# Gated linear attention ahead of a windowed-attention stack: outputs of heads 1 and 3 kept in exchanged halves of the tokens

### What does this kernel compute?

```python
# x: layernormed [B=2, T=1024, 128]; per head q,k,g: 32 wide, v: 64 wide
def step(S, inp):                       # one chunk of 64 tokens
    qb, kb, vb, bb = inp
    qg = qb * jnp.exp(bb) * scale
    kd = kb * jnp.exp(-bb)
    A = jnp.einsum('bhtd,bhsd->bhts', qg, kd)
    A = jnp.where(mask, A, 0.0)
    o = jnp.einsum('bhts,bhsv->bhtv', A, vb) + jnp.einsum('bhtd,bhdv->bhtv', qg, S)
    b_last = bb[:, :, -1:, :]
    kg = kb * jnp.exp(b_last - bb)
    S = S * jnp.exp(b_last[:, :, 0, :])[..., None] + jnp.einsum('bhtd,bhtv->bhdv', kg, vb)
    return (S, o)
...
o = o * jax.lax.rsqrt(jnp.mean(o * o, axis=-1, keepdims=True) + EPS) * rms_w
o = o.reshape(B, T, HEADS * HDV)
o = o * jax.nn.silu(x @ Wg)
return o @ Wo
```

### What does the change do?

For heads 1 and 3 the outputs and output gates of a sequence's second chunk lie in the lower half of the partitions, and above them, in the same columns, those of the other sequence's first chunk. `intra_outputs` thereby names all four quarters. The gates are projected from tokens shifted by 64, for which the transposed x gets 64 more columns (a second copy on ScalarE, `xwrap_ready`), and the columns of the gate weights, the rows of the out weights and the transposes of the outputs are put in the matching order. `project_vg` issues values and the gates of heads 0 and 2 in one product of 384 columns and the gates of heads 1 and 3 in one of 128, instead of one of 512.

```diff
+        XW = PW + CH
+        xn_t = sb("xn_t", 2 * XW)
...
-            sp.dma_start(wvg_sb[:, GV:2 * GV], Wg).then_inc(d["d_vg"], 16)
+            wgv = Wg.rearrange("k (a c e) -> k c a e", a=2, c=2)
+            for c in range(2):
+                sp.dma_start(wvg_sb[:, GV + c * P:GV + (c + 1) * P].rearrange("p (a e) -> p a e", a=2),
+                             wgv[:, c]).then_inc(d["d_vg"], 16)
...
+            def output_at(b, h, c):
+
+                if h % 2:
+                    return slice((1 - c) * CH, (2 - c) * CH), head_at(b if c else 1 - b, h)
+                return slice(c * CH, (c + 1) * CH), head_at(b, h)
+
             def mix_bank_read(beside=None):
 
-                for product, readers in (("x", ("xnt_ready",)), ...
+                for product, readers in (("x", ("xwrap_ready",)), ...
...
                 for b in range(B):
-                    at = (par * B + b) * P
-                    ins = mm(b_vg[b], xn_t[:, at:at + P], wvg_sb[:, :])
+                    at = par * XW + b * P
+                    mm(b_vg[b][:, 0:GV + P], xn_t[:, at:at + P], wvg_sb[:, 0:GV + P])
+                wait(pe, s["xwrap_ready"], t + 1)
+                for b in range(B):
+                    at = par * XW + b * P + CH
+                    ins = mm(b_vg[b][:, GV + P:2 * GV], xn_t[:, at:at + P], wvg_sb[:, GV + P:2 * GV])
                 ins.then_inc(s["vg_done"], 1)
...
# intra_outputs
-                            ins = mm(bank[6 + h % 2][r, at:at + GDV], a_t[r, a_at:a_at + CH], v_sb[r, v_at:v_at + GDV],
+                            q, o_at = output_at(b, h, c)
+                            ins = mm(bank[6 + h % 2][q, o_at:o_at + GDV], a_t[r, a_at:a_at + CH], v_sb[r, v_at:v_at + GDV],
...
# scores_beside_states and state_outputs
-                                ins = mm(bank[6 + hp][c * CH:(c + 1) * CH, head_at(b, h):head_at(b, h) + GDV],
+                                q, o_at = output_at(b, h, c)
+                                ins = mm(bank[6 + hp][q, o_at:o_at + GDV],
...
# copy_xn_t, on ScalarE
-                act.activation(xn_t[:, par * PW:(par + 1) * PW], b_xg, ACT.Copy).then_inc(s["xnt_ready"], 1)
+                act.activation(xn_t[:, par * XW:par * XW + PW], b_xg, ACT.Copy).then_inc(s["xnt_ready"], 1)
+                act.activation(xn_t[:, par * XW + PW:(par + 1) * XW], b_xg[:, 0:CH], ACT.Copy).then_inc(s["xwrap_ready"], 1)
```

More of the change, by code:

```diff
@@ L118, in build_program @@
         gate, og1, o_sq = z_t[:, 0:2 * VW], z_t[:, 2 * VW:3 * VW], z_t[:, 3 * VW:4 * VW]
-        xn, xn_t, qg, kd = (middle[:, 2 * D + i * 2 * PW:2 * D + (i + 1) * 2 * PW] for i in range(4))
+        xn, qg, kd = (middle[:, 2 * D + i * 2 * PW:2 * D + (i + 1) * 2 * PW] for i in (0, 2, 3))
+        XW = PW + CH
+        xn_t = sb("xn_t", 2 * XW)
         probs = sb("probs", 2 * AH * P)
@@ L184, in build_program @@
             "zero_state zero_scores zero_pool cast_consts col_consts w1t_done w1t_ready wgk_done wgk_ready wout_ready "
-            "x_stats x_aggr x_ln x_rstd xn_ready xt_done xnt_ready vg_done proj_done v_ready "
+            "x_stats x_aggr x_ln x_rstd xn_ready xt_done xnt_ready xwrap_ready vg_done proj_done v_ready "
             "gin_ready gexp_ready glog_ready gsig_ready gate_ready gk_done kabs_ready kexp_ready "
@@ L285, in _ @@
                              x[b, 2 * P:T, :].rearrange("(t p) d -> p t d", p=P)).then_inc(d["d_x2"], 16)
-            sp.dma_start(wout_sb[:, :].rearrange("p (c n) -> p c n", c=2),
-                         Wo.rearrange("(c p) n -> p c n", p=P)).then_inc(d["d_out_w"], 16)
+            for a in range(2):
+                sp.dma_start(wout_sb[a * GDV:(a + 1) * GDV, :].rearrange("p (c n) -> p c n", c=2),
+                             Wo[a * 2 * GDV:(a + 1) * 2 * GDV, :].rearrange("(c e) n -> e c n", c=2)
+                             ).then_inc(d["d_out_w"], 16)
             for h2 in range(P // GDV):
@@ L686, in _ @@
                                     "o", "wo", "z"), 0)
+            def output_at(b, h, c):
+                if h % 2:
+                    return slice((1 - c) * CH, (2 - c) * CH), head_at(b if c else 1 - b, h)
+                return slice(c * CH, (c + 1) * CH), head_at(b, h)
             def mix_bank_read(beside=None):
-                for product, readers in (("x", ("xnt_ready",)), ("gate", ("kabs_ready", "gmin_ready")), ("y", ("yn_ready",)),
+                for product, readers in (("x", ("xwrap_ready",)), ("gate", ("kabs_ready", "gmin_ready")), ("y", ("yn_ready",)),
                                          ("in", ("ht_ready",)), ("wo", ("mid_ready",)), ("z", ("z_ready",))):
@@ L717, in project_gate @@
                     pe.wait_ge(s["wgk_ready"], 1)
-                mm(b_xg, wgk_sb[:, :], xn_t[:, par * PW:(par + 1) * PW]).then_inc(s["gk_done"], 1)
+                mm(b_xg, wgk_sb[:, :], xn_t[:, par * XW:par * XW + PW]).then_inc(s["gk_done"], 1)
             def project_qk(t, par):
-                a = xn_t[:, par * PW:(par + 1) * PW]
+                a = xn_t[:, par * XW:par * XW + PW]
                 wait(pe, s["xnt_ready"], t + 1)
@@ L737, in project_vg @@
                 if t == 0:
-                    pe.wait_ge(d["d_vg"], 2 * 16)
+                    pe.wait_ge(d["d_vg"], 3 * 16)
                 for b in range(B):
-                    at = (par * B + b) * P
-                    ins = mm(b_vg[b], xn_t[:, at:at + P], wvg_sb[:, :])
+                    at = par * XW + b * P
[4 more added lines that the diff above has]
+                    ins = mm(b_vg[b][:, GV + P:2 * GV], xn_t[:, at:at + P], wvg_sb[:, GV + P:2 * GV])
                 ins.then_inc(s["vg_done"], 1)
@@ L784, in scores_beside_states @@
                                 q_at, s_at = (1 - par) * PW + b * P + c * CH, (((1 - par) * 2 + c) * B + b) * GDV
-                                stated = mm(bank[6 + hp][c * CH:(c + 1) * CH, head_at(b, h):head_at(b, h) + GDV],
+                                q, o_at = output_at(b, h, c)
+                                stated = mm(bank[6 + hp][q, o_at:o_at + GDV],
                                             qg[r, q_at:q_at + CH], state[r, s_at:s_at + GDV], start=False, stop=True, skip=True)
@@ L850, in transpose_o @@
                 for i in range(2 * B):
-                    ins = pe.transpose(bank[3][:, i * P:(i + 1) * P],
-                                       og2[:, par * VW + i * P:par * VW + (i + 1) * P], ident)
+                    o = bank[3][:, i * P:(i + 1) * P]
+                    if i == B:
+                        o = bank[3][:, B * P + CH:(B + 1) * P + CH]
+                    elif i == B + 1:
+                        o = bank[3][:, B * P:2 * B * P].rearrange("p (c k) -> p c k", k=CH)[:, ::-3, :]
+                    ins = pe.transpose(o, og2[:, par * VW + i * P:par * VW + (i + 1) * P], ident)
                 ins.then_inc(s["ogt_done"], 1)
@@ L862, in project_out @@
                     for c in range(2):
-                        at = par * VW + (b * 2 + c) * P
+                        at = par * VW + (c * B + b) * P
                         ins = mm(y_cols(t)[:, b * D:(b + 1) * D], og_t[:, at:at + P],
@@ L1303, in scale_out_weights @@
             def scale_out_weights():
-                act.wait_ge(d["d_out_w"], 16)
+                act.wait_ge(d["d_out_w"], 2 * 16)
                 act.wait_ge(d["d_rms"], 2 * 16)
@@ L1963, in gate_input @@
                 wait(dve, s["gate_ready"], t - 1)
-                dve.tensor_scalar(gate_in[:, par * VW:(par + 1) * VW].rearrange("p (b v) -> p b v", b=B),
-                                  b_vg.rearrange("p (b v) -> p b v", b=B)[:, :, GV:2 * GV], -87.0, None, ALU.max
+                dve.tensor_scalar(gate_in[:, par * VW:(par + 1) * VW].rearrange("p (i b v) -> p b i v", i=2, b=B),
+                                  b_vg.rearrange("p (b v) -> p b v", b=B)[:, :, GV:2 * GV]
+                                  .rearrange("p b (i v) -> p b i v", i=2), -87.0, None, ALU.max
                                   ).then_inc(s["gin_ready"], 1)
@@ L1976, in scale_o @@
                 wait(dve, s["og2_ready"], t)
-                dve.tensor_tensor(og1[:, :].rearrange("p (g i v) -> p i g v", i=2, v=GDV),
+                dve.tensor_tensor(og1[:, :].rearrange("p (i g v) -> p i g v", i=2, v=GDV),
                                   both(6, 0, HC).rearrange("p i (g v) -> p i g v", v=GDV),
```

### Where does the old version spend its time?

How to read it: one execution, slowest core, us unless ns; L and a number is a source line. 1 busy time by engine, 2 the same in 40 slices (tenths; PEclk the granted TensorE clock), 3 DMA queues, 4 the chain that set the end, 5 groups by cost and what they waited for, 6 DMA issues and landing times. The chain is left out here.

```text
span 413.3 us, 13811 instructions
## 1 busy us (share of the span) xinstructions
PE 392.4 (95%) x5363; PEld 263.6 (64%) x5363; DVE 332.0 (80%) x717; ACT 305.1 (74%) x658; POOL 289.0 (70%) x284
## 2 busy tenths in 40 slices
PE   5999999989999999999999998999999999999994
PEld 2566765657667676666765565676666767665563
DVE  4778878999889998999654568898998999863676
ACT  3888879677888888888754257788888888875324
POOL 2598898998888888787716256768787787761425
PEclk9999999999999999999999999999999999999998
DMA  7850000000000000000000000000000000000002
GB/s 194 298 130 4 3 3 3 2 2 3 14 8 16 10 9 11 13 9 8 9 13 9 0 2 3 8 9 12 12 7 10 14 9 10 12 5 16 16 28 65
DMA packets 21057, 10.42 MB, mean 25 GB/s; under 512 B 13252, under 2 KB 20224, under 8 KB 20992
## 3 DMA queue, kind: packets, MB, share of 16 engines
q1 hardware_dynamic: 20384, 9.32, 8.3%
q10 hardware_dynamic: 608, 0.21, 0.2%
HBM read 6.38 MB, written 1.05 MB: 18 GB/s over the span
## 5 line engine op out<-in xcount | busy, mean ns | idle before, releaser
L478 POOL TENSOR_TENSOR qr<-rot 128x1024 f32<-128x1024 f32 x32 | 75.8, 2370 | 29.2 <-POOL v_mix L510 15.0
L681 PE MATMUL psum<-wqkv_sb,h_t 128*128 128x512 f32 x192 | 93.4, 597 | 0.0
L487 POOL TENSOR_TENSOR qr<-qr,inv 128x1024 f32<-128x1024 f32 x32 | 60.9, 1902 | 22.0 <-ACT inv L1480 21.9
L2139 DVE TENSOR_REDUCE ss<-sq 128x16 f32<-128x1024 f32 x32 | 38.9, 1216 | 13.4 <-ACT sq L1469 13.4
L681 PEld LDWEIGHTS psum<-v_mix,probs_t 128*64 128x64 f32 x512 | 32.2, 137 | 22.7 <-ACT probs_t L1512 22.2
L2159 DVE TENSOR_REDUCE neg_max<-psum 128x4 f32<-128x512 f32 x64 | 40.9, 680 | 4.8 <-PE psum L681 4.5
L681 PE MATMUL psum<-z_t,w_sb 128*128 128x512 f32 (+1 forms) x96 | 44.7, 595 | 0.0
L1496 ACT ACTIVATE probs<-probs 128x512 f32<-128x512 f32 x62 | 38.0, 630 | 7.8 <-DVE probs L2166 5.3
L2131 DVE TENSOR_TENSOR rot<-psum,cos_t 128x1024 f32<-128x1024 f32 x32 | 39.1, 1223 | 5.5 <-PE psum L681 3.7
L681 PEld LDWEIGHTS psum<-wqkv_sb,h_t 128*128 128x128 f32 x192 | 31.6, 191 | 17.4 <-issue 16.2
L1440 ACT ACTIVATE gelu<-psum,columns 128x512 f32<-128x512 f32 (+1 forms) x24 | 16.4, 685 | 34.2 <-PE psum L681 34.2
(11 more groups left out here) (157 smaller groups left out, 903.4 us busy)
## 6 DMA issues: line engine op xcount, KB each, us to landing
wqkv_sb<-in_L_ffn_wqkv SPq DMA_DIRECT2D x1, 1536.0 KB, 9.7
hcat<-middle SPq DMA_DIRECT2D x32, 32.0 KB
hcat<-middle SPq DMA_DIRECT2D x32, 31.8 KB
out_x<-pong SPq DMA_DIRECT2D x7, 128.0 KB, 1.8
x_in<-in_L_attn_x SPq DMA_DIRECT2D x2, 384.0 KB, 4.3
w_sb<-in_L_ffn_w SPq DMA_DIRECT2D x1, 682.0 KB
cos_base<-rotary_cos SPq DMA_DIRECT2D x1, 512.0 KB, 5.0
sin_base<-rotary_sin SPq DMA_DIRECT2D x1, 512.0 KB, 6.1
```

The source lines that it names most:

```text
L478: pool.tensor_tensor(o, a, b[:, :, ::-1, :], ALU.add).then_inc(s["add_ready"], 1)
L487: pool.tensor_tensor(a, a, inv[:, :].unsqueeze(2).to_broadcast([P, 2 * AH, DH]), ALU.mult).then_inc(s["qr_ready"], 1)
L681: return pe.matmul(o, w, m, start=start, stop=stop, skip_group_check=skip)
L2139: dve.tensor_reduce(ss[:, 0:4 * AH:2], sq[:, :].rearrange("p (h e) -> p h e", e=DH), AX.X, ALU.add).then_inc(s["ss_ready"], 1)
```

### How long did it take before?

| | |
|---|---|
| time, median of 3 | 414.78 us |
| profiled execution, its time | 415.12 us |
| profiled execution, its span | 413.3 us |
| TensorE busy over the span | 392.4 us (95%) |
| VectorE | 332.0 us (80%) |
| ScalarE | 305.1 us (74%) |
| GpSimd | 289.0 us (70%) |
| 50 to 60 us: TensorE, VectorE, ScalarE, GpSimd | 9.50, 7.93, 7.44, 9.09 us |
| 80 to 90 us: the same | 9.76, 10.00, 7.66, 9.35 us |

### Did it help?

Run time stayed within half a per cent, up by 0.33%.

The changed kernel takes 416.34 us (median of 7 runs, 415.33 to 416.52), the kernel before 414.88 us beside it (median of 7, 414.36 to 415.32): ratio 1.0033, 95% interval 1.0023 to 1.0043, so it is 0.33% slower, clear of the noise. The profiled execution took 416.52 us with a span of 414.7 us; TensorE's busy time fell from 392.4 to 390.2 us.

The account below looks back on a forecast made before the run. The prediction took the recurrent stage's round (VectorE up to the state sum, scores and state products, ScalarE's squares, VectorE again) as the bound. 414.8 us - 0.7 kept + 0.4 lost at the start gave 414.5 us, range 412.7 to 415.8.

Parts of the forecast that it names:

- no change as the likeliest case: Whole kernel: time within 0.2% of the kernel before, chance 0.45; faster by over 0.2% 0.31, slower 0.24.
- the round that sets the step: Recurrent stage: VectorE's operations up to the state sum, scores and state products, ScalarE's squares, VectorE again; waits 0.59 and 1.08 us.
- The 0.7 us that was counted as kept: Recurrent stage: part of up to 3.7 us less net TensorE work that shortens the kernel, where TensorE happens to be late.
- 0.11 us a step: Value and gate products: four long instructions become eight, four short at 0.145 us each; 0.9 us more work in all.
- ScalarE's idle time: Second copy on ScalarE: priced at 0.27 us, 2.2 us in eight steps, mostly falling where ScalarE is idle.
- about 0.3 us was forecast: Start of the kernel: the gate product also waits behind the second copy, about 0.3 us lost.
- The 0.1 us for the pieces of the first value and gate products: Start of the kernel: the pieces of the first value and gate products lose 0.1 us more.
- The slower way that was named: Every step: copy delays ScalarE and gate product (2.2 us), split adds 0.9 us, nothing gained; about 417 us, 416 if half absorbed.

### Why was the prediction wrong?

The forecast was 414.5 us, within 412.7 to 415.8, with no change as the likeliest case; the time was 416.34 us, 0.33% slower (interval 0.23 to 0.43%). The loss of 1.46 us has two causes of about the same size: a block of TensorE's instructions that arrives late in the third step, and the second copy, behind which TensorE's gate products wait.

- **Right: almost all of the gain goes nowhere.** It was said that the products inside chunks lie beside the round that sets the step, and that their shortening turns into longer waits for the state sum. They fell from 1.15 to 0.69 us in every step. With the exchanged halves alone, TensorE's waits from 20 to 90 us grew from 2.9 to 3.7 us for the state sum and, more, from 0.7 to 2.6 us for VectorE's gate input, which the prediction did not name; the kernel then took 415.18 us, against 414.95 before (ratio 1.0002, interval 0.9991 to 1.0012). The 0.7 us that was counted as kept is not there.
- **Wrong: what the split costs was counted as work, not as instructions.** The split of the value and gate products was priced at 0.11 us a step. They took 1.90 instead of 1.88 us, and with the weights loaded late and the second copy left out the split cost nothing that can be measured (414.77 us, ratio 1.0003). But it puts eight more instructions into each step of TensorE's stream, weight loads counted, and that moves the edges of the blocks in which instructions load. In the kernel before, the edge behind about 217 matmuls is reached at about 25 us and the block is there; the packet that loads it began at 22.0 to 22.4 us. In the changed kernel the edge falls on the last instruction of the third step's split product: it lies some 12 matmuls earlier in the program, four for each of three steps, and is reached at 24.87 us, although the program runs 0.43 us late, while the packet began only at 22.8 to 23.2 us. TensorE stands for 0.39 us, and the state sums of the second step are 1.09 us late where those of the first were 0.43. The loads of weights for later layers delay the packet by about 2.8 us in both kernels (4.0 and 3.2 us between the profiles with early and late loads, less the 1.24 and 0.36 us by which those with late loads are ahead at the first step's second state sum; an estimate from stretches of 0.4 us). The changed kernel's packet is thus not held up for longer; TensorE reaches the edge 1.7 to 2.1 us after the packet has begun, in the kernel before 2.6 to 3.0 us after. **This late instruction block is about one half of the loss:** with those weights loaded after 40 us the gap is gone and the changed kernel takes 415.53 us (ratio 1.0016 instead of 1.0033), while the same edit leaves the kernel before where it was (414.75 us, ratio 1.0003).
- **Wrong: the second copy was put into ScalarE's idle time.** The rows cited for that show no idle time of ScalarE, but in the first two steps the copy does fall into such time: ScalarE stands idle again for 0.74 and 0.36 us soon behind it. What was missed is who waits for it, except in the first step, where about 0.3 us was forecast. The gate product writes the bank that the copy reads, so TensorE waits, in its fixed order, and everything behind it with it. With the weights loaded late, from the transposes of x to the gate product it takes 1.33 us with the copy and 1.16 us without in the first step; from the q and k products to the gate product 1.12 instead of 0.91 us in the second, of which 0.07 us is left at the next state sum. In the fifth step the late gate product holds up the decay behind it, and with it the state sums go from 1.18 us late in the third step to 1.35 in the fourth (with the weights loaded late from 1.33 to 1.50). That is 0.17 + 0.07 + 0.17 = 0.41 us. **It is the other half:** with the late weights, leaving the copy out as well brought 415.53 down to 414.77 us, the time of the kernel before. The intervals of the two steps from 1.0033 over 1.0016 to 1.0003 overlap a little (1.0023 to 1.0043, 1.0007 to 1.0025, 0.9993 to 1.0012), so the halves are rough; that the two together are the whole is clear.
- **The 0.1 us for the pieces of the first value and gate products** is not seen: these products begin at 8.13 us in the changed kernel, while the gate product ahead of them (7.15 to 8.34 us) is still in flight. With gate and out weights loaded in one piece each the changed kernel still took 416.12 us.
- **The slower way that was named** (copy and split work in every step, about 416 us if half absorbed) came out near the time by luck. The copy counts in three steps, not eight, and the split not as work at all. Its own terms give 414.8 + 2.2 + 0.9 = 417.9 us at worst, not 417.
- **Why taking one part out did not help much.** With the second copy alone left out the changed kernel took 415.95 us, with values and gates in one product alone 415.68 us, with the weights in one piece alone 416.12 us. In each of the three a block edge still met a late block: behind 342, 340 and 216 matmuls, for 1.12, 0.46 and 0.39 us. A part that is taken out moves the program against its own instruction loads.

The Trainium skill, "Runtime: NRT & Kernel Launch", section "Instruction fetch mechanics", says that instructions are refilled in blocks of 16 KiB, 256 instructions, through a DMA queue of the engine's own. The traces agree: 0.70 MB in 43 packets, which is 16 KB each, and gaps 248 to 252 TensorE instructions apart, matmuls and weight loads counted. The Trainium skill, in the same section, calls the cost of an edge "mostly hidden"; here it was hidden in the kernel before and stood open for 0.39 to 1.12 us in the changed kernel and three variants of it, so the measurement decides.

What stays open: of the 0.76 us that leaving the copy out gave back, the traces place 0.41 us. The two profiles differ by another 0.50 us in the first value and gate products (3.46 us with the copy, 2.96 without), where TensorE still runs at a slower rate; that differs between executions of other kernels too, and whether the copy has a part in it is not shown. For the same reason the profiled execution of the changed kernel was 0.43 us late already at the first step, of which the copy explains 0.24 us; the rest is taken as a difference between executions.

### What carries over to other kernels?

A change that adds instructions to a dense engine at a time of heavy loading has to be checked for the edges of its instruction blocks: a wait put down to "issue" that moves by whole blocks from variant to variant points to them, and here loading later what is needed later took it away. When a helper operation is put on an idle engine, ask which wait lists its completion joins; here one small copy, and the wait for it before its bank is written again, cost about as much as the late instruction block. And a product that gets shorter is worth something only if the wait behind it gets shorter too.

### What did the runs show of the hardware that was not expected?

- At the four gaps, TensorE went on 2.1 to 2.8 us after an instruction packet had begun. Under full DMA load the packets began later: at 22.0 us in the kernel before, at 18.0 us in the same kernel with the weights loaded late, whose profile was 1.24 us ahead by then.
- On four quarters of the array 32 instructions of 64 x 64 took 0.69 us, on two 1.15 us. One of them takes 0.22 us on average, so the time beyond that was halved, from 0.93 to 0.47 us.
- TensorE starts at a lower rate: a 128 x 128 weight load takes 0.34 us there and 0.19 us later, although the granted clock reads 1.00 in these stretches, which is the upper of its two levels (1.2 and 2.4 GHz). When the rate rose differed from execution to execution, while TensorE was working without a break from the first gate product on: the first value and gate products took 3.62 us in the kernel before, 2.67 us in the same kernel with later weights, 3.62 us in the changed one, where the q and k products behind them were slow as well (1.53 us instead of 1.03). One profile was therefore up to about a microsecond ahead of another, and two profiles have to be compared from a common point behind the start.
